# Second self attention of a decoder: TensorE's loop of four passes written out

## The diff under test

Only TensorE's loop in the second self attention is written out. The pass number is then a number of the program, so that the counts in TensorE's waits are constants, and the body stands four times in its instruction stream. The loops of ScalarE, VectorE, GpSimd and the DMA queue stay.

```diff
@@ self_attention1, @block.tensor @@
                 project_qk(0, j)
             for j in range(G):
                 project_v(0, j)
-            with pe.Fori(0, N - 1) as i:
+            for i in range(N - 1):
                 for j in range(G):
                     scores(i, j)
                 turn(i + 1)
```

## What the kernel has to compute

```python
x = _layernorm(x + _L1_attn_ref(x, L1_attn_ln_scale, L1_attn_ln_bias, L1_attn_qkv_kernel, L1_attn_out_kernel), axis=-1)
# _L1_attn_ref, s = 32, b = 100, h = 128:
ln_out = (inputs_q - mu) * jax.lax.rsqrt(var + LN_EPS) * ln_scale + ln_bias
qkv = jnp.einsum('sbh,htk->stbk', ln_out, qkv_kernel)
logits = jnp.einsum('qbhd,kbhd->bhqk', q, k) * scale
logits = jnp.where(causal[None, None], logits, jnp.asarray(NEG_INF, logits.dtype))
attn = jax.nn.softmax(logits, axis=-1)
ctx = jnp.einsum('bhqk,kbhd->qbhd', attn, v).reshape(s, b, NUM_HEADS * HEAD_DIM)
return jnp.einsum('sbk,kh->sbh', ctx, out_kernel)
```

## The kernel as it stood

| what | value |
|---|---|
| time, median of three runs (all) | 3504.61 us (3504.61, 3497.18, 3505.52) |
| the profiled execution's own time | 3499.13 us |
| its span | 3497.4 us |
| busy over the span: TensorE matmul, VectorE, ScalarE, GpSimd | 88%, 73%, 61%, 29% |
| second self attention, TensorE's first and last matmul | 1833.3 to 2197.2 us |
| VectorE in a pass: one reduction of scores / one addition | 0.42 / 0.42 us |
| VectorE in a pass: statistics of five tiles, their aggregates, the variance | 1.07, 0.45, 0.17 us |
| VectorE in a pass: normalising five tiles | 1.36 us |
| granted clock of TensorE over the whole kernel | 0.927 |

### One profiled run, no edit

How to read it: one execution, slowest core, us unless ns; L and a number is a source line. 1 busy time by engine, 2 the same in 40 slices (tenths; PEclk the granted TensorE clock), 3 DMA queues, 4 the chain that set the end, 5 groups by cost and what they waited for, 6 DMA issues and landing times. The chain is left out here.

```text
span 3497.4 us, 114385 instructions
## 1 busy us (share of the span) xinstructions
PE 3061.3 (88%) x45355; PEld 2270.7 (65%) x45355; DVE 2569.5 (73%) x3986; ACT 2122.8 (61%) x4956; POOL 1016.6 (29%) x1240
## 2 busy tenths in 40 slices
PE   7987799999999999963329888599999999999996
PEld 5655477777777777742327766367777777777764
DVE  5555688888888888848865556678888888878873
ACT  4554377777777777752215333167777777777775
POOL 3323434343343433201100000333434333343400
PEclk9998899999999999986668878699999999999998
DMA  0001766666666666600010000576767777676632
GB/s 23 14 14 40 149 139 138 139 140 139 139 140 139 141 141 140 126 24 23 19 49 2 21 19 9 103 140 134 139 137 141 138 138 141 138 140 135 137 72 67
DMA packets 288583, 346.90 MB, mean 99 GB/s; under 512 B 138770, under 2 KB 201274, under 8 KB 287962
## 3 DMA queue, kind: packets, MB, share of 16 engines
q1 hardware_dynamic: 281530, 336.70, 47.0%
q10 hardware_dynamic: 6560, 3.28, 0.3%
HBM read 248.69 MB, written 90.73 MB: 97 GB/s over the span
## 5 line engine op out<-in xcount | busy, mean ns | idle before, releaser
L589 DVE TENSOR_REDUCE xa_max_parts<-xa_m_bank 100x2 f32<-100x964 f32 x1536 | 1721.0, 1155 | 427.7 <-PE xa_m_bank L394 425.1
L498 ACT ACTIVATE xa_probs<-xa_s_bank 128x400 f32<-128x400 f32 x3072 | 1487.7, 504 | 609.2 <-PE xa_s_bank L408 533.1
L408 PE MATMUL xa_s_bank<-xa_q_exp,xa_kop 128*128 128x200 bf16 x6144 | 915.7, 251 | 32.7 <-DMA xa_q_exp<-xa_shift 19.4
L394 PE MATMUL xa_m_bank<-xa_kop,xa_q_max 128*100 128x482 bf16 x3072 | 889.2, 372 | 23.4 <-DMA xa_q_max<-q_scratch 16.8
L408 PEld LDWEIGHTS xa_s_bank<-xa_q_exp,xa_kop 128*128 128x128 bf16 x6144 | 495.4, 98 | 400.1 <-ACT xa_probs L498 131.3
L427 PE MATMUL xa_o_bank<-xa_probs,xa_v_op 128*9 128x100 f32 x24576 | 671.2, 250 | 0.0
L427 PEld LDWEIGHTS xa_o_bank<-xa_probs,xa_v_op 128*9 128x9 f32 x24576 | 487.0, 90 | 141.2 <-issue 88.7
L394 PEld LDWEIGHTS xa_m_bank<-xa_kop,xa_q_max 128*100 128x100 bf16 x3072 | 321.7, 125 | 44.4 <-DMA xa_q_max<-q_scratch 18.1
L624 POOL TENSOR_TENSOR xa_rstd<-xa_var_eps,xa_expo 100x1 f32<-100x1 f32 x64 | 34.9, 545 | 986.0 <-DVE xa_var_eps L576 986.0
L370 PE MATMUL xa_misc<-xa_ctx_k,xa_wk 96*128 96x241 f32 (+1 forms) x768 | 233.4, 390 | 11.2 <-DMA xa_ctx_k<-ctx_t 6.0
L378 PE MATMUL xa_misc<-xa_wv,xa_ctx_v 96*128 96x128 f32 x1536 | 238.6, 278 | 0.4 <-ACT xa_v_op L483 0.3
(11 more groups left out here) (223 smaller groups left out, 3196.8 us busy)
## 6 DMA issues: line engine op xcount, KB each, us to landing
k_scratch<-xa_kparts SPq DMA_DIRECT2D x128, 541.5 KB, 6.1
xa_kop<-k_scratch SPq DMA_DIRECT2D x512, 135.4 KB
xa_kop<-k_scratch SPq DMA_DIRECT2D x512, 90.2 KB
xa_ctx_k<-ctx_t SPq DMA_DIRECT2D x64, 541.5 KB, 7.7
xa_ctx_v<-ctx_t SPq DMA_DIRECT2D x64, 541.5 KB, 6.4
xa_kop<-k_scratch SPq DMA_DIRECT2D x512, 45.1 KB
xa_q_max<-q_scratch SPq DMA_DIRECT2D x128, 75.0 KB, 3.7
xa_q_exp<-xa_shift SPq DMA_DIRECT2D x512, 0.8 KB
```

What stands on the lines that cost most here:

```text
L394: last = pe.matmul(m_bank[u % 2][0:Q, j, 0:MW], q_max[:, par, h, :], kop[:, par, h // 2, k0:k0 + MW], start=True, stop=True)
L408: last = pe.matmul(s_bank[s % 2][:, Q * j:Q * (j + 2)], kop[:, par, h // 2, 128 * t:128 * (t + 1)], q_exp[:, par, h:h + 2, :], start=True, ...
L498: nc.scalar.activation(probs[:, s % NP, :], s_bank[s % 2][:, 0:4 * Q], ACT.Exp, scale=SCALE).then_inc(exp_done, 1)
L589: nc.vector.tensor_reduce(parts[:, 2 * u:2 * u + 2], m_bank[u % 2][0:Q, :, 0:MW], AX.X, ALU.max).then_inc(max_taken, 1)
```

## Timing with the edit

Change in run time: -0.35%.

| | before | after |
|---|---|---|
| time, median of 11 runs | 3503.06 us (3497.18 to 3512.31) | 3489.19 us (3486.51 to 3496.65) |
| ratio to before | | 0.9965, 95% interval 0.9955 to 0.9975 |
| span of the profiled execution | 3497.4 us | 3487.9 us |
| second self attention, first matmul to the first operation of the next stage | 373.7 us | 364.2 us |
| first score of pass 1 to first score of pass 5 | 282.7 us | 269.8 us |

The kernel is faster by 0.35% by the ratio, about 12 us; the two medians differ by 13.9 us. In the two traces the stage accounts for all of the difference: 9.5 us of the stage, 9.5 us of the span.

What follows compares the result with a forecast made beforehand. TensorE was taken to set the stage's pace, its scores short of instructions behind jumps; of 21 us to gain, the late row load left 3.4, 4.3 and 5.2 us, 13 us in all, giving 3491 us, range 3482 to 3500 us.

Steps and rivals of the forecast that it cites:

- the scores behind a jump: TensorE's scores in passes entered by the jump back: short of instructions, taking 23.1, 24.0 and 24.9 us.
- code entered by falling through: TensorE's code behind the loop starts at once; the first pass, also fallen into, needs 17.0 us for its scores.
- The cap: Next rows' load queued behind the previous store reaches VectorE late, limiting gains to 3.4, 4.3 and 5.2 us, 13 us in all.
- jump and stalls: TensorE's three later passes, each running like the first, would lose 6.0, 6.9 and 7.9 us, 21 us in all.
- VectorE's scaling of the second pass: After the late rows, statistics, reductions and normalising, VectorE's scaling comes at about 1948.4 instead of 1951.74.
- The arithmetic on registers: Register arithmetic for TensorE's waits in the loop goes when written out; no size of its own was given.
- the way to slower: Written-out stream, fetched cold, starves TensorE's projections by some 5 us in three passes: 3520 us; slower by over 0.3%: chance 0.05.
- the stages behind: Stages after the second self attention move forward unchanged; no change in their length.

## Afterwards

### Why the prediction was right, and what it left out

**What made the kernel faster: the three jumps back on TensorE are gone.** The three passes behind them, each counted from the end of an output projection to the first projection of q, got 13.8 us shorter in all, and most of that is the jumps and a smaller part the register arithmetic for the waits. The prediction held that the scores behind a jump are short of instructions and that code entered by falling through starts at once. That was right. With one jump kept of three, only the pass behind it stayed long (24.6 us, its neighbours 21.6 and 22.1 us), and the kernel stood at 0.9978 of before, against 0.9965 with none. With one jump kept and VectorE's rows loaded early, so that nothing else bound, the pass behind the jump took 25.9 us and its neighbours 19.2 and 20.3 us. With all jumps kept and the rows loaded early, passes behind a jump took 24.0 to 24.8 us. So a jump costs 4 to 6 us. Most of it is idle time: the pass of 25.9 us idled 9.0 us for "issue", its neighbours 4.3 and 5.9 us, and the first two stalls, at the entry and 17 products later, took 2.0 and 2.4 us (1.9 and 1.9 us in the second pass of the kernel before). The rest is busy time, 16.2 us against 14.4 and 13.8 us, at a mean granted clock of 0.58 against 0.62 and 0.65: 64 matmuls take 1.08 us at a clock of 0.50 and 0.76 us at 1.00. The Trainium skill, in "Runtime: NRT & Kernel Launch", section "Instruction fetch mechanics", says that instructions come in sequential blocks of 16 KiB and that a taken branch out of the blocks at hand has to wait for its target to be fetched. The trace agrees: the packets of the instruction queue hold 16 KB each, and three, one and no jumps gave 351, 346 and 343 of them.

**The cap: 13 us of 20 to 21 us.** The prediction said that jump and stalls were worth 21 us if each pass ran like the first, but that the rows of the next pass, loaded behind a store in the same queue, would leave 3.4, 4.3 and 5.2 us, 13 us in all. The scores did shrink by 20 us, and the passes by 3.1, 5.3 and 5.4 us, 13.8 us in all. VectorE's scaling of the second pass, which lets TensorE go on, was forecast at 20.6 us behind the output projection and came at 20.8 us. Without the cap, with the rows loaded early, the three passes lost 22.4 us (78.0 to 55.6 us), near the 21 us. That the load was the cap is shown from both sides: issuing it earlier changed nothing with the loop (1.0001) and took the kernel from 0.9965 to 0.9933 with the passes written out.

**The arithmetic on registers.** The prediction named it and gave it no price, since it took the first pass, which has the arithmetic too, as its measure. Written out, the first pass itself got 1.7 us shorter (19.0 to 17.4 us). Over the seven traces the first pass took 18.5 to 19.9 us in the four kernels that work out their waits on registers and 17.1 to 17.4 us in the three that do not. In the two later passes that neither followed a jump nor waited long for VectorE, keeping the arithmetic cost 1.0 and 1.6 us. The difference shows as idle time for "issue" (in the first pass 3.9 to 5.2 us with the arithmetic, 3.0 to 3.2 us without), and how the arithmetic brings it about was not isolated. In passes 2 to 4 of the changed kernel this gain is largely inside the wait for VectorE and cannot be seen by itself.

**The steps that missed.** The prediction counted only the passes behind a jump. Three terms were left out. One is the gain of the first pass, above, 1.7 us. The second is a loss: the four projections of q and k inside the loop took 79.5 us before and 82.1 us after, 2.6 us more, at a granted clock of 0.87 to 0.89 instead of 0.88 to 0.93. A lower clock goes with the longer time here, but what lowered it was not isolated. The wait for VectorE ahead of them does not explain it by itself: in the first pass, with 0.6 us of wait, the projections took 20.8 us at 0.87 in the changed kernel, and 19.4 us at 0.93 behind the same wait once the rows were loaded earlier. Even the projections ahead of the loop, which no edit touched, differ between the traces (19.0 to 19.8 us, and 0.6 us more after than before). It is not the case that the prediction named as the way to slower either, a written-out stream that starves in the projections by some 5 us a pass: no idle time for "issue" stands in any of them. The third is the last pass, whose code was not touched: from its first score to the end of its output projection it took 52.0 us before and 54.7 us after. Its scores stalled longer for "issue" and its output projection took 10.3 instead of 9.2 us. Without register arithmetic in TensorE's stream (loops of one trip, or written out with the early load) this part took 55.0 and 54.5 us; with it, 52.2, 53.1 and 54.4 us. So the loss may belong to the change, but what sets it was not isolated. The 2.7 us of the last pass and the 0.6 us ahead of the loop are why the stage got only 9.5 us shorter in the traces, while the stretch from the first score to the last pass got 12.9 us shorter. That the stages behind would move forward unchanged did hold: they took 1290.4 and 1291.2 us.

The sum therefore came out near the measured one with small terms missing on either side: 13.8 + 1.7 - 2.6 = 12.9 us up to the last pass, and about 3 us less at the end of the stage. The mechanism and the cap were right. That the total came within 1 or 2 us is in part luck: with the missing terms the two traces show 9.5 us, while the timed runs show 12 us, and their interval leaves room for terms of this size. Forecast were 3491 us and 13 us of gain; measured were 3489.19 us and a ratio worth 12 us (9 to 16 us by its interval).

### What to carry to other kernels

Look for "issue" at the top of a loop's body and again a few instructions behind it. A loop whose body does not stay on the chip pays for each jump, here 4 to 6 us. It may be expected to pay most where many short instructions follow the jump, as small matmuls do here; a loop with another start was not tried.

Before writing a loop out, ask which other engine or load ends just ahead of the stall: that one is the new limit. Here it was only a transfer queued behind a store; moving it cost nothing (1.0001 alone) and nearly doubled the gain (0.9965 to 0.9933). An edit that shows no gain alone may be the other half of one that does.

### What the runs showed of the hardware

- Even a straight stream shows pauses where the matmuls are small. Written out, with the early load, TensorE still stood idle for "issue" for 19.7 us in the stage, all of it within the scores, in pauses of 0.5 to 1.9 us. Between two such pauses lie about 127 matmuls (in the first pass, 51, 64 and 10 of the scores and two of the mask), each with its weight load, so about 254 instructions. If one packet of 16 KB holds just these, an instruction takes some 64 bytes, by an estimate from the packet size; with 8 to 9 packets for the 1,075 matmuls of a pass that agrees. That the pauses are a want of instructions rests on this spacing. "Instruction fetch mechanics" in "Runtime: NRT & Kernel Launch" of the Trainium skill calls the crossing of a block mostly hidden. In the projections of q and k, where 160 products take 19 to 21 us, the trace agrees; in the scores, where 64 take 0.76 us, it does not, and the measurement decides.
- A compare-and-branch that is not taken, with the other instructions of a loop of one trip, cost nothing that the time shows (four loops of one trip: 0.9965, like written out; first pass 17.4 us in both).
- The same 160 matmuls of the projections took from 19.35 us at a granted clock of 0.93 to 20.77 us at 0.87, in the first pass of two kernels whose TensorE streams are the same. Differences of a few us between two single traces of this stage (1.4 us here, in one of the loop's four projections of q and k) can be that alone.
